# Setup of a two-layer attention kernel in another order

## What was changed

The first two tiles of x and wqkv are loaded ahead of W_tern and the other weights; wqkv gets a semaphore of its own. The clears of v1 and qrows leave GpSimd's constants: v1 is cleared on GpSimd behind the scale of tile 1, qrows on VectorE in two halves, as 32-bit words. The first tile's normalization and its projections are issued ahead of the loop, with the ternary weights between them. The scaling of Wq and Wk, which stood ahead of all tiles, goes to the start of turn 1 of the first sequence on VectorE, and its matmuls to the end of turn 0 on TensorE. Inside the loop, three waits are added to every tile: for the cleared v1, for the cleared qrows, and for the scaled weights. `is_new` keeps the loop from issuing again what was issued ahead of it. The functions `ternary_weights`, `key_constants`, `constants`, `turn_ternary` hold code that stood in line before.

```diff
@@ sync: loads
             for t in range(W):
                 load(0, t)
+            sp.dma_start(wqkv[:], W_qkv.rearrange("(c p) n -> p c n", p=P)).then_inc(s["w_front"], 16)
+            for dst, src in ((am[0][:, 0:C * D].rearrange("p (c n) -> p c n", c=C), W_tern.rearrange("(c p) n -> p c n", p=P)),
+                             (alpha_col[:], alpha.partition_broadcast(P))):
+                sp.dma_start(dst, src).then_inc(s["w_small"], 16)
...
-            loads = [(wqkv[:], W_qkv.rearrange("(c p) n -> p c n", p=P)), (bias0_row[:], bias0.partition_broadcast(P)),
...
@@ gpsimd: constants
-            g.memset(v1[:], 0.0).then_inc(s["filled"], 1)
-            for i in range(2):
-                g.memset(qrows[:, i * TILES // 2:(i + 1) * TILES // 2, :, :, :], 0.0).then_inc(s["filled"], 1)
...
-            g.memset(v1[:, :, :, HD:HD + 1], 1.0).then_inc(s["const"], 1)
...
-            pool.wait_ge(s["w_all"], 16 * LOADS)
-            pool.wait_ge(s["odd_even"], 1)
-            pool.wait_ge(s["ratio"], 1)
-            g.tensor_tensor(ratio[:, 1:2], ratio[:, 0:1], quarter[:, 0:1], ALU.pow).then_inc(s["root"], 1)
+            def root_of_ratio():
+
+                pool.wait_ge(s["ratio"], 1)
+                g.tensor_tensor(ratio[:, 1:2], ratio[:, 0:1], quarter[:, 0:1], ALU.pow).then_inc(s["root"], 1)
...
+                    pool.wait_ge(s["v1_zero"], 2)
...
+                if b == 0:
+                    scale_x(0)
+                    scale_x(1)
+                    g.memset(v1[:], 0.0).then_inc(s["v1_zero"], 1)
+                    pool.wait_ge(s["v1_zero"], 1)
+                    g.memset(v1[:, :, :, HD:HD + 1], 1.0).then_inc(s["v1_zero"], 1)
+                    pool.wait_ge(s["odd_even"], 1)
+                    pool.wait_ge(s["w_all"], 16 * LOADS)
                 for i in range(-2, TILES):
+                    if b == 0 and i == 1:
+                        root_of_ratio()
...
-                    if is_tile(i + 2):
+                    if is_new(b, i + 2, 2):
...
@@ scalar
-            act.wait_ge(s["tern_ps"], 1)
-            a.activation(tern_t[:], bk_(0, 0).rearrange("p (c n) -> p c n", c=C), ACT.Copy).then_inc(s["tern"], 1)
-            act.wait_ge(s["eps_rows"], 1)
...
+                    act.wait_ge(s["zeroed"], 2)
...
+                if b == 0:
+                    center_x(0)
+                    normal_x(0)
+                    center_x(1)
+                    copy_x(0)
+                    normal_x(1)
+                    relu_keys(0)
+                    exp_keys(0)
+                    copy_values(0)
+                    exp_queries(0)
+                    act.wait_ge(s["tern_ps"], 1)
+                    a.activation(tern_t[:], bk_(0, 0).rearrange("p (c n) -> p c n", c=C), ACT.Copy).then_inc(s["tern"], 1)
+                    act.wait_ge(s["eps_rows"], 1)
...
@@ vector
+            def ternary_weights():
+
...
+                dve.wait_ge(s["w_small"], 32)
+                v.scalar_tensor_tensor(out=mag, in0=raw, scalar=-1.0, in1=raw, op0=ALU.mult, op1=ALU.max).then_inc(s["abs_set"], 1)
+                dve.wait_ge(s["abs_set"], 1)
+                v.reduce_sum(tsum[:], mag, AX_X).then_inc(s["sum_set"], 1)
+                dve.wait_ge(s["total_ps"], 1)
+                v.tensor_scalar(delta[:, 0:1], bk_(0, 1)[:, 0:1], 1.0 / (D * D), 0.7, ALU.mult, ALU.mult).then_inc(s["delta_set"], 1)
...
+            def key_constants():
+
+                for j in range(W):
+                    v.memset(ktok[j][:], 0.0).then_inc(s["k_rows"], 1)
+                dve.wait_ge(s["k_rows"], W)
...
+            def constants():
+
+                dve.wait_ge(s["const"], CONSTS)
+                v.reduce_sum(eps_rows[:], eps_pick[:], AX_X).then_inc(s["eps_rows"], 1)
+                v.reduce_sum(odd_even[:], head_rows[:].rearrange("p (r i) -> p i r", i=2), AX_X).then_inc(s["odd_even"], 1)
...
+            def scale_projections():
+
+                dve.wait_ge(s["w_all"], 16 * LOADS)
+
+                NQK_ = D + KV * HD
+                parts = (slice(0, D), slice(D, NQK_))
+                squares = yt[0][:].rearrange("p r n -> p (r n)")[:, 0:C * NQK_].rearrange("p (c n) -> p c n", c=C)
+                sizes = yt[1][:].rearrange("p r n -> p (r n)")[:, 0:NQK_]
+                v.tensor_tensor(squares, w1[:, :, 0:NQK_], w1[:, :, 0:NQK_], ALU.mult).then_inc(s["squares"], 1)
+                v.scalar_tensor_tensor(out=sizes, in0=bias1_row[:, 0:NQK_], scalar=-1.0, in1=bias1_row[:, 0:NQK_], op0=ALU.mult,
+                                       op1=ALU.max).then_inc(s["bias_max"], 1)
+                dve.wait_ge(s["bias_max"], 1)
...
+                dve.wait_ge(s["norms_ps"], 1)
+                for i, some in enumerate(parts):
+                    v.reduce_max(norms[:, i:i + 1], bk_(0, 2)[:, some], AX_X).then_inc(s["norms"], 1)
...
+                v.tensor_tensor(ratio[:, 0:1], bound[:, 1:2], spread[:, 0:1], ALU.mult).then_inc(s["ratio"], 1)
+                dve.wait_ge(s["root"], 1)
+                v.tensor_scalar(spread[:, 1:2], ratio[:, 1:2], SPLIT, None, ALU.mult).then_inc(s["spread"], 1)
...
+                for i, some in enumerate(parts):
+                    v.tensor_scalar(w1[:, :, some], w1[:, :, some], power[:, i:i + 1], None, ALU.mult).then_inc(s["scaled"], 1)
+                    v.tensor_scalar(bias1_row[:, some], bias1_row[:, some], power[:, i:i + 1], None, ALU.mult
+                                    ).then_inc(s["scaled"], 1)
+                dve.wait_ge(s["scaled"], 4)
...
+            def clear_rows(half):
+
+                some = slice(half * TILES // 2, (half + 1) * TILES // 2)
+                v.memset(qrows[:, some, :, :, :].rearrange("p t h s d -> p (t h s d)").bitcast(U32), 0).then_inc(s["zeroed"], 1)
...
+                if b == 0:
+                    statistics_x(0)
+                    statistics_x(1)
+                    constants()
+                    clear_rows(0)
+                    ternary_weights()
+                    phi_keys(0)
+                    phi_queries(0)
+                    clear_rows(1)
+                    key_constants()
                 for i in range(-2, TILES):
+                    if b == 0 and i == 1:
+                        scale_projections()
                     early(i - 1, 9, sides=(1,))
...
@@ tensor
+            def total():
+
+                pe.wait_ge(s["sum_set"], 1)
+                mm(bk_(0, 1)[:, 0:1], ones[:], tsum[:], start=True, stop=True).then_inc(s["total_ps"], 1)
...
+            def projection_norms():
+
+                NQK_ = D + KV * HD
+                pe.wait_ge(s["w_all"], 16 * LOADS)
+                pe.wait_ge(s["k_rows"], 3 * W)
+                pe.wait_ge(s["squares"], 1)
+                squares = yt[0][:].rearrange("p r n -> p (r n)")
+                for c in range(C):
+                    last = mm(bk_(0, 2)[:, 0:NQK_], ones[:], squares[:, c * NQK_:(c + 1) * NQK_], start=c == 0, stop=c == C - 1)
+                last.then_inc(s["norms_ps"], 1)
+
...
+                    if b == 0 and t_ == 2:
+                        pe.wait_ge(s["norms"], 2)
...
+                    if b == 0 and t_ == 0:
+                        pe.wait_ge(s["tern"], 1)
...
+                    if b == 0 and t_ == 0:
+                        pe.wait_ge(s["w_all"], 16 * LOADS)
...
+                    pe.wait_ge(s["scaled"], 4)
...
+                if b == 0:
+                    turn_x(0)
+                    total()
+                    pe.wait_ge(s["w_front"], 16)
+                    project_kv(0)
+                    project_q(0)
+                    turn_ternary()
...
+                    if b == 0 and i == 0:
+                        projection_norms()
```

More of the change, by code:

```diff
@@ L58 @@
 EPS_DEN = 1e-6
-LOADS = 17
-CONSTS = 9
+LOADS = 16
+CONSTS = 8
 SPLIT = 8388609.0
@@ L285, in two_layers @@
         mrest = sb("mrest", [P, 2, RB])
-        names = """w_small w_all filled const total_ps abs_set sum_set delta_set ndelta above tern tern_ps k_rows eps_rows
+        names = """w_front w_small w_all zeroed v1_zero filled const total_ps abs_set sum_set delta_set ndelta above tern tern_ps k_rows eps_rows
         xb st mv veps veps2 rstd xc xn xnT_ps xnT q_ps kv_ps negq negk expq expk vaug phiq phik phikT_ps phikT
@@ L336, in is_tile, with is_new @@
             return 0 <= t < TILES
+        def is_new(b, t, ahead):
+            return is_tile(t) and (b > 0 or t >= ahead)
         def early_entry(b, i, slot):
@@ L355, in _ @@
         def _(sp):
-            for dst, src in ((am[0][:, 0:C * D].rearrange("p (c n) -> p c n", c=C), W_tern.rearrange("(c p) n -> p c n", p=P)),
-                             (alpha_col[:], alpha.partition_broadcast(P))):
-                sp.dma_start(dst, src).then_inc(s["w_small"], 16)
-            loads = [(wqkv[:], W_qkv.rearrange("(c p) n -> p c n", p=P)), (bias0_row[:], bias0.partition_broadcast(P)),
[L360 to L377, removed]
             def load(b, t):
@@ L419, in _ @@
                 load(0, t)
```

(158 more changed lines are left out.)

## The program it belongs to

```python
xn = _layernorm(x)
x = x + _L0_attn_ref(xn, mask, W_qkv, W_out) + _L0_ffn_ref(xn, weight, alpha, bias)
xn = _layernorm(x)
x = x + _L1_attn_ref(xn, Wq, bq, Wk, bk, Wv, bv, Wo, bo) + _L1_ffn_ref(xn, gate_w, Wu, Wv, Wo)
# _L0_ffn_ref
delta = 0.7 * jnp.mean(jnp.abs(weight))
w_ternary = jnp.where(weight > delta, 1.0, jnp.where(weight < -delta, -1.0, 0.0))
out = jnp.einsum('bsd,od->bso', xn, w_ternary * alpha) + bias
```

## Baseline

| what | value |
|---|---|
| median of three runs | 3828.94 us (3819.49 to 3830.83) |
| the profiled execution | 3823.66 us, its span 3821.7 us |
| PE busy | 3632.2 us, 95% of the span |
| DVE, ACT, POOL busy | 3171.8, 2718.7, 826.8 us |
| from issue to landing: one tile of x, wqkv, woe (medians, over the first 120 us where there are several) | 2.5, 5.6, 5.0 us |
| chain that ended last, by engine | PE 75%, ACT 14%, DVE 5%, POOL 3%, issue 3% |
| PE busy from 0 to 20.06 us, and from 20.06 to 31.62 us | 0.00 and 4.17 us |

### One profiled run, no edit

The page is one execution under the profiler, slowest core; times in us unless marked ns, Lnnn a source line. Parts: engine busy times, 40 slices in busy tenths (PEclk is TensorE's granted clock), DMA queues, the critical chain, the costliest instruction groups (busy, mean ns, idle before and its releaser), DMA issues.

```text
span 3821.7 us, 80235 instructions
## 1 busy us (share of the span) xinstructions
PE 3632.2 (95%) x31722; PEld 1500.0 (39%) x31722; DVE 3171.8 (83%) x6057; ACT 2718.7 (71%) x3714; POOL 826.8 (22%) x1696
## 2 busy tenths in 40 slices
PE   5999999999899999999989999999998999999998
PEld 3566222222466522222246652222225665222222
DVE  3798999997389899999638989999953998999994
ACT  3444888889544488888944448888894445888888
POOL 5554000000355400000045540000004553000000
PEclk9999999999999999999999999999999999999999
DMA  1000000000000000000000000000000000000000
GB/s 51 15 14 13 14 12 1 12 7 1 13 14 16 23 1 12 1 12 7 1 15 14 14 24 1 12 1 12 7 1 16 14 14 19 1 12 1 12 7 7
DMA packets 43425, 42.71 MB, mean 11 GB/s; under 512 B 8112, under 2 KB 42800, under 8 KB 43056
## 3 DMA queue, kind: packets, MB, share of 16 engines
q1 hardware_dynamic: 43056, 37.57, 3.2%
HBM read 20.78 MB, written 16.78 MB: 10 GB/s over the span
## 4 chain that ended last, share of the span: by engine, by line
PE 75%; ACT 14%; DVE 5%; POOL 3%; issue 3%; ACTq 0%; POOLq 0%; DVEq 0%
PE bank L1693 22%; PE bank L1523 14%; ACT am L856 11%; PE bank L1681 10%; DVE mx L1087 4%; PE bank L1291 3%; PE bank L1443 3%; PE bank L1455 2%; PE bank L1433 2%; PE bank L1512 2%; PE bank L1343 2%; PE bank L1359 2%; PE bank L1363 2%; PE bank L1739 1%; ACT q L835 1%
## 5 line engine op out<-in xcount | busy, mean ns | idle before, releaser
L1087 DVE TENSOR_REDUCE mx<-bank 128x1 f32<-128x512 f32 (+1 forms) x4096 | 2556.7, 682 | 81.6 <-PE bank L1523 65.3
L856 ACT ACTIVATE am<-bank 128x1024 f32<-128x1024 f32 x2048 | 1980.5, 1022 | 274.1 <-PE bank L1681 247.7
L1693 PE MATMUL bank<-am,v 128*32 128x256 f32 (+1 forms) x11104 | 1170.2, 493 | 3.1 <-ACT am L856 2.3
L1681 PE MATMUL bank<-q,k 50*128 50x512 f16 x4096 | 736.8, 382 | 49.7 <-ACT am L856 14.4
L1523 PE MATMUL bank<-k,q 48*128 48x512 f16 (+1 forms) x6400 | 760.6, 305 | 23.1 <-DVE mx L1087 10.1
L1523 PEld LDWEIGHTS bank<-k,q 48*128 48x128 f16 x6400 | 244.0, 94 | 652.6 <-DVE mx L1087 539.4
L612 POOL TENSOR_TENSOR qrows<-mmax,per_unit 128x8 f16<-128x8 f32 x128 | 29.3, 229 | 2129.3 <-DVE mmax L1095 2129.3
L1681 PEld LDWEIGHTS bank<-q,k 50*128 50x128 f16 x4096 | 193.9, 93 | 596.6 <-ACT am L856 405.6
L1693 PEld LDWEIGHTS bank<-am,v 128*32 128x32 f32 x11104 | 220.3, 108 | 406.4 <-issue 398.3
L678 ACT ACTIVATE am<-bank 128x512 f32<-128x512 f32 x128 | 69.5, 595 | 213.4 <-PE bank L1343 213.4
L515 POOL TENSOR_TENSOR am<-am,causal 128x512 f32<-128x512 f32 x128 | 159.7, 1269 | 233.7 <-ACT am L678 233.7
(11 more groups left out here) (179 smaller groups left out, 3677.1 us busy)
## 6 DMA issues: line engine op xcount, KB each, us to landing
xin<-in_L_attn_x_dram SPq DMA_DIRECT2D x64, 128.0 KB, 2.2
xres_dram<-xn2T SPq DMA_DIRECT2D x64, 128.0 KB, 1.7
yt<-xres_dram SPq DMA_DIRECT2D x16, 512.0 KB, 3.8
out_dram<-yt SPq DMA_DIRECT2D x16, 512.0 KB, 2.9
wqkv<-in_L_attn_W_qkv_dram SPq DMA_DIRECT2D x1, 768.0 KB, 5.6
wu<-in_L_ffn_Wu_dram SPq DMA_DIRECT2D x2, 256.0 KB, 5.2
wve<-in_L_ffn_Wv_dram SPq DMA_DIRECT2D x2, 256.0 KB, 5.6
woe<-in_L_ffn_Wo_dram SPq DMA_DIRECT2D x1, 512.0 KB, 5.0
```

The costliest lines, as they stand in the source:

```text
L856: a.activation(probs[step % PROBS_RING][:, 2 * pair:2 * pair + 2, :], score_banks(entry), ACT.Exp, scale=HD ** -0.5).then_inc(s["s_read"], 1)
L1087: v.reduce_max(mx[pu % MAX_RING][:, side, r:r + rows, column:column + 1] if rows == 1 else mx[pu % MAX_RING][:, side, r:r + rows, column], ...
L1681: last = mm(score_banks(entry)[:, side, :], k1[rows, g, key], full[rows, :], start=True, stop=True)
L1693: last = mm(banks[HB * h:HB * (h + 1), O_BANK, some], v1[:, kc, grp % KV, :], probs[step % PROBS_RING][:, h, some], start=kc == 0 and firs ...
```

## Expected

It took the serial setup in the first 60 us as lying on the chain, with later tiles at TensorE's pace. State 19.5 us earlier, less 5.5 us for scaling, gives net 14 us: 3815 us, between 3806 and 3825.

## Timing with the edit

Run time stayed within half a per cent, down by 0.31%.

The changed kernel took 3814.18 us (median of 20 runs, 3805.44 to 3820.07) against 3826.47 us before (median of 20 runs, 3818.61 to 3835.76): 12.3 us less. The ratio is 0.9969, with a 95% interval of 0.9961 to 0.9977.

What follows compares the result with a forecast made beforehand.

Steps and rivals of the forecast that it cites:

- The sum for the head: Head, up to the first tile's state: it comes near 22.5 instead of 42.01 us, 19.5 us earlier.
- the order of VectorE's steps: VectorE, head: constants to 5 us, clear to 9.4, absolute sum to 11, exponentials to 17.2, second clear to 21.6, key constants 22.3.
- 6.5 us for the first projections with the exponentials: First tile, behind the absolute sum: TensorE's first projections and the exponentials take some 6.5 us, to 17.2 us.
- The estimate of 4.4 us for each clear of 4,096 words: VectorE, head: each half of the qrows clear costs 4.4 us, estimated from 512 words in 0.55 us.
- the clears removed: Head: clears of 13.79 us for qrows and some 1.8 us for v1 go, so constants are ready near 5 us.
- the landing of the weights: Head of the changed kernel: the last weights land near 20.7 us, in time for the state near 22.5 us.
- The scaling: In front of the first tile's residual: norms onward 4.0 us, with its matmuls some 5.5 us, all exposed.
- the net: Whole kernel: the state's 19.5 us gain less the scaling's 5.5 us leaves net 14 us.
- a microsecond or so for the three waits added to each tile: Loop, 64 tiles: three more waits in each may cost a microsecond or so.
- its way to a slower kernel: Every tile: waits stretch the chain by some 0.36 us, 23 us over 64 tiles, giving 3838 us; chance of slower 0.04.

## Afterwards

### Why the prediction was right, and where it was not

**The main cause.** The kernel became 12.3 us faster because the first tile no longer stands behind the setup but runs inside it. Two marks show it: the first tile's state (the sum of keys times values, first seen on VectorE), and the lead in tile 1, which is how much earlier the experts' first matmul of that tile starts than in the kernel before (67.95 against 81.23 us, 13.28 us). Before, three things followed each other: constants at 20.06 us, behind 13.79 us of clears on GpSimd; the ternary weights and the scaling, until 31.62 us; then the first tile, whose state came at 42.01 us. After, the constants are there at 4.4 us, the first projections start at 10.82 us on wqkv alone, while the other weights land, and the state comes at 22.54 us. The runs show that this order is what counts: with one wait that held the first projections until all weights had landed, all else of the change being kept, the state came at 32.19 us and 9.65 of the 13.28 us of lead in tile 1 were gone; the kernel took 3824.35 us, against 3826.69 us for the kernel before in the same series. The new order of the loads is a condition of this: x was issued first at 15.70 us before, behind all weights, and at 0.79 us after. What it is worth by itself isn't shown, as no run put the old order of loads back alone.

**The sum for the head held.** The forecast put the state near 22.5 us, along the order of VectorE's steps, and it came at 22.54 us. The steps ended at 9.05 us (first clear, forecast 9.4), 10.32 us (absolute sum, 11), 17.61 us (first queries, 17.2) and 21.89 us (second clear, 21.6). The 17.2 us don't follow from the forecast's own terms, 11 us and 6.5 us for the first projections with the exponentials; these took 17.61 - 10.82 = 6.79 us, and the sum before them was done sooner than forecast. The estimate of 4.4 us for each clear of 4,096 words, scaled from 512 words at 0.55 us, came out as 3.47 us in the row and 0.80 to 0.86 us of idle time ahead of it, 4.3 us together. The Trainium skill (page "VectorE: DVE Perf Modes", section "Zero memsets can be issued as uint32 (trn2)") says that a memset takes a cycle for each element whatever its type, so that zeros written as 32-bit words halve the count of 16-bit ones. The trace agrees with a fixed time for each word, 1.07 ns in the 512 words and 1.05 ns in the 4,096 with their idle time; the halving isn't shown by any run here, as none clears 16-bit zeros of this size on VectorE.

**The clears were given too much.** The forecast began its account with the clears removed, 13.79 us for qrows and 1.8 us for v1, as if the constants' wait were the thing that held the head. With the clears alone moved, the rest in its old order, tile 1's experts came only 5.11 us earlier and the time was 3822.48 against 3826.69 us: the scaling then waited for the last weights until 19.64 us. With the clears of qrows alone put back on GpSimd in the changed kernel, tile 1's experts came 5.18 us later. The forecast looked at the landing of the weights only in the changed kernel, and there it did not bind: GpSimd had them at 20.50 us, and VectorE was clearing until 21.89 us. The sum was right in spite of this, because it walked through the changed order as a whole and charged the clears on VectorE. They are moved, not gone: from the constants to the state it is 18.10 us in the changed kernel, and 10.27 us with the clears back on GpSimd. Of the 7.83 us between them 0.86 us is the eight matmuls of the queries, which took 1.91 us against 1.05 us; the rest is an estimate, 7.0 us, of what the two clears, 8.6 us together, still cost in the first tile's chain. What the parts are worth one by one (5.18 us the clears, 9.65 us the early projections, each taken back alone) adds up to more than 13.28 us, which fits two limits near 20 us, either of which is enough to hold the head.

**The scaling was undersized.** The forecast let it cost 5.5 us in front of the first tile's residual. Without the scaling the residual came 5.30 us earlier, so that much is its exposed time, but tile 1's experts came 6.23 us earlier. The difference of 0.93 us is seen in TensorE's clock: behind the scaling TensorE had stood idle for 6.22 us (2.12 us without the scaling), and the granted clock from 44 to 50 us was 0.50, the lower of its two levels of 1.2 and 2.4 GHz. There the two transposes ahead of the experts took 0.69 us against 0.44 us where the scaling was left out, and the twenty matmuls from the experts' first on 5.24 us against 4.53 us. So the net was 14.17 us at the residual, as forecast with 14, but 13.28 us a turn later.

**The waits in every tile cost nothing that shows.** The forecast named a microsecond or so for the three waits added to each tile, which its 3815 us don't hold, and its way to a slower kernel was 0.36 us in each of 64 tiles. The lead over the kernel before was 13.28 us in tile 1 and 13.12 us in tile 14: 0.16 us in thirteen turns, 12 ns each, where 0.36 us a turn would have cost 4.7 us. From the first tile of the second sequence to the last of the fourth it went from 12.42 to 12.51 us: nothing is lost in the other 48 tiles.

**From 13.28 to 12.3 us.** The lead at the end of the two profiled executions is 12.4 us, and that of the medians 12.3 us. The forecast had 14 us. Of what is missing, 0.7 us is the scaling's price behind the residual, and 0.70 us of lead goes between tile 14 of the first sequence (13.12 us) and the second sequence (12.42 us), not in the tiles' turns but around the first sequence's second-layer attention. What takes it stays open: there is one trace of each kernel, and executions of one and the same kernel spread over 15 us.

**Luck in the time.** The forecast of 3815 us lies within a microsecond of the measured 3814.18 us, closer than its steps deserve. It took 14 us from 3828.94 us, the median of three runs, and the median of twenty is 3826.47 us, 2.5 us lower; the gain was 1.7 us smaller than forecast. The two misses offset each other.

Whether the scaling could be hidden behind the residual, where the experts would run beside it, was not tried.

### What to carry to other kernels

Before a wait at the start of a kernel is priced, look for what is ready at nearly the same time: with constants at 20.06 us and the last weights at 19.64 us, taking the first away alone brought 5 us and not 15. Work that is taken from one engine's setup costs again where it lands: some 7 us of the two clears' 8.6 us stood in the first tile's chain on VectorE. A setup is shortened most by letting the first tile's chain start on the one load that it needs, with the rest of the setup in the gaps of that chain. A setup step moved behind the first tile is not free: what of it stands in front of the next step of the tile is paid in full, and TensorE, idle meanwhile, may come back at the lower clock (here 6.22 us idle, then 0.50 from 44 to 50 us).

### What the runs showed of the hardware

- VectorE and GpSimd held each other up in the scaling. The 128x320 operation with both inputs in SBUF took 1.33 us beside GpSimd's phiqx, and 0.48 us before, where GpSimd stood idle; phiqx itself took 1.55 us there and 1.04 us at 20.50 us. The product of 128x640 that VectorE had begun at 35.62 us, ahead of phiqx at 35.78 us, was not slowed (0.81 us, and 0.82 us before). The Trainium skill (page "SBUF — State Buffer", section "Who interferes with whom") states that a VectorE instruction with two SBUF inputs contends with a GpSimd instruction that reads SBUF; the trace agrees in the two rows that ran side by side. This cost the chain little: the norms were read at 38.37 us, 0.23 us behind the end of their matmuls at 36.90 + 1.24 = 38.14 us, and could not have been read before that.
- The first projections of the changed kernel, four matmuls of 128x512 at 10.82 us, took 3.76 us, and four like them took 3.54 us at 27.11 us and 1.98 us at 72.51 us. The granted clock in the table of stages is 1.00, 0.50 and 1.00 there. So in the first stretch the column doesn't fit the durations, and these are the better guide.
- The spread between executions goes with TensorE's clock: of the changed kernel's 20 executions the longest span, 3818.1 us, has the lowest mean granted clock, 0.988, and the shortest, 3803.0 us, the highest, 0.993; the correlation over all 20 is -0.97. Which of the two drives the other isn't shown.
- Each clear of 4,096 words on VectorE is preceded by 0.80 to 0.86 us of idle time that no wait in the profile explains, in all kernels that have it. With it a clear takes 4.3 us. What it is stays open.
